# Experts taken in the order of their counts, the four smallest in jobs of 32 rows

## The diff under test

The keys 16 x count - e are sorted on VectorE in two rounds of eight; the low four bits of a key give the expert's place in the table. All loops go by rank. Ranks 0 to 11 run as before in jobs of 128 rows. Ranks 12 to 15 run in jobs of 32 rows: `xT` is the stationary operand, 32 columns wide, four chunks of the hidden dimension go to the four column strips of the array, the products are transposed back, the down matmuls again go to four strips, and a last matmul adds the strips. The weights of ranks 0 and 1 are loaded after the counts and ahead of the first rows, those of ranks 2 and 3 after the rows of rank 0.

```diff
@@ SyncE
-            for e in range(WBUFS):
-                load_expert(e, e)
-
+            sp.wait_ge(d_cnt, 1)
+            for rank in range(2):
+                load_expert(rank, rank)
             sp.wait_ge(s_scat, 16 * NT * TOPK)
-            sp.wait_ge(d_cnt, 1)
...
             sp.reg_mov(past, load_slots(0))
+            for rank in range(2, WBUFS):
+                load_expert(rank, rank)
             sp.reg_mov(latest, load_slots(1))
+            def load_quarters(rank):
+                e = first_row(rank)
+                n = quarters_of(sp, rank)
+                with sp.Fori(0, n) as j:
+                    sp.wait_ge(g_free, free)
+                    sp.reg_add(free, free, 1)
+                    sp.dma_start(xin[0:QW, :], xs[bass.ds(e * T + j * QW, QW), :]).then_inc(s_xin, 16)
+                return n
@@ GpSimd
-                pool.indirect_dma_start(ys[:, :], bass.IndirectOffsetOnAxis(ap=row_u[:, 0:1], axis=0), yout[:], None,
+                pool.indirect_dma_start(ys[:, :], bass.IndirectOffsetOnAxis(ap=row_u[0:rows, 0:1], axis=0), yout[0:rows, :], None,
                                         compute_op=ALU.add).then_inc(s_yst, 16)
@@ ScalarE
+            with act.Fori(0, quarters) as g:
+                for k, (chunks, w) in enumerate(BLOCKS):
+                    rows = QW * len(chunks)
+                    act.wait_ge(p_uq, g * 3 + (k + 1))
+                    act.activation(silu[0:rows, k, :], UQ[k][0:rows, 0:P], ACT.Silu).then_inc(a_sq, 1)
+                act.wait_ge(p_xT, large + g + 2)
+                act.copy(xT[:], XP[:, 0:P]).then_inc(a_xT, 1)
+                for k, (chunks, w) in enumerate(BLOCKS):
+                    act.wait_ge(p_tq, g * 3 + (k + 1))
+                    act.copy(hqT[:, k, 0:QW * len(chunks)], TQ[k][:, 0:QW * len(chunks)]).then_inc(a_tq, 1)
@@ VectorE
-            link(dve.tensor_tensor(steps_hit[:], TOT_P.unsqueeze(2).broadcast_to([P, E, NT]), slot_steps[:], ALU.is_gt))
-            link(dve.reduce_sum(cnt[:, 0:E], steps_hit[:], AX_X))
-            link(dve.reduce_sum(cnt[:, E:E + 1], cnt[:, 0:E], AX_X))
-            dve.tensor_copy(cnt_i[:], cnt[:]).then_inc(d_cnt, 1)
+            link(dve.scalar_tensor_tensor(out=ekeys[:], in0=TOT_P, scalar=16.0, in1=key_base[:], op0=ALU.mult, op1=ALU.subtract))
+            link(dve.max(sorted_keys[:, 0:8], ekeys[:]))
+            link(dve.match_replace(keys_left[:], sorted_keys[:, 0:8], ekeys[:], -1.0))
+            link(dve.max(sorted_keys[:, 8:16], keys_left[:]))
+            dve.tensor_copy(keys_i[:], sorted_keys[:])
+            dve.tensor_tensor(steps_hit[:], sorted_keys[:].unsqueeze(2).broadcast_to([P, E, NT]), slot_steps[:], ALU.is_gt)
+            link(dve.tensor_tensor(quarters_hit[:], sorted_keys[:, LARGE:E].unsqueeze(2).broadcast_to([P, WBUFS, T // QW]), quarter_steps[:], ALU.is_gt))
+            dve.tensor_scalar(cnt_i[:, E + 2:2 * E + 2], keys_i[:], E - 1, None, ALU.bitwise_and)
...
+            link(dve.reduce_sum(cnt[:, E + 1:E + 2], cnt[:, LARGE:E], AX_X))
+            dve.tensor_copy(cnt_i[:, 0:E + 2], cnt[:]).then_inc(d_cnt, 1)
...
+            with dve.Fori(0, quarters) as g:
+                for k, (chunks, w) in enumerate(BLOCKS):
+                    rows = QW * len(chunks)
+                    dve.wait_ge(a_sq, g * 3 + (k + 1))
+                    dve.tensor_mul(hq[0:rows, k, :], silu[0:rows, k, :], UQ[k][0:rows, P:2 * P]).then_inc(d_hq, 1)
+                dve.wait_ge(p_dq, g + 1)
+                dve.tensor_copy(yq[:], YP[:, 0:C]).then_inc(d_yq, 1)
+                dve.wait_ge(g_rows, large + g + 1)
+                dve.wait_ge(p_sq, g + 1)
+                dve.tensor_scalar(yout[0:QW, :], SQ[0:QW, :], w_cur[0:QW, 0:1], None, ALU.mult).then_inc(d_y, 1)
@@ TensorE
+            for buf in range(WBUFS):
+                n = quarters_of(pe, LARGE + buf)
...
+                with pe.Fori(0, n) as j:
+                    g = pe.snap(g0 + j)
+                    pe.wait_ge(a_xT, large + g + 1)
+                    for k, (chunks, _) in enumerate(BLOCKS):
+                        for half, u in ((0, wb1), (1, wb2)):
+                            for s, c in enumerate(chunks):
+                                c0, w = CHUNKS[c]
+                                ins = pe.matmul(UQ[k][s * QW:(s + 1) * QW, half * P:half * P + w], xT[:, 0:QW], u[:, buf, c0:c0 + w], start=True, stop=True)
+                        ins.then_inc(p_uq, 1)
+                    slot_xT((large + g) * 16 + 32)
+                    for k, (chunks, _) in enumerate(BLOCKS):
+                        rows = QW * len(chunks)
+                        pe.wait_ge(d_hq, g * 3 + (k + 1))
+                        pe.transpose(TQ[k][:, 0:rows], hq[0:rows, k, :], ident[0:rows, 0:rows]).then_inc(p_tq, 1)
+                    for k, (chunks, _) in enumerate(BLOCKS):
+                        pe.wait_ge(a_tq, g * 3 + (k + 1))
+                        for s, c in enumerate(chunks):
+                            w = CHUNKS[c][1]
+                            ins = pe.matmul(YP[s * QW:(s + 1) * QW, 0:C], hqT[0:w, k, s * QW:(s + 1) * QW], wb3[0:w, buf, c, :], start=(k == 0), stop=(c + 4 > FULL))
+                    ins.then_inc(p_dq, 1)
+                    pe.wait_ge(d_yq, g + 1)
+                    pe.matmul(SQ[0:QW, :], strip_sum[:], yq[:], start=True, stop=True).then_inc(p_sq, 1)
```

More of the change, by code:

```diff
@@ L39, in hybrid_block_kernel @@
     NG = len(BY_GROUP)
-    MAX_SLOTS = T * TOPK // P + E
+    LARGE = E - WBUFS
+    QW = P // 4
+    BLOCKS = [(range(0, 4), P), (range(4, 8), P), (range(8, FULL + 1), P)]
+    MAX_SLOTS = T * TOPK // P + LARGE
+    MAX_QUARTERS = T * TOPK // E * WBUFS // QW + WBUFS
     STRIPS, PARITIES, SW = 4, 2, C // 4
@@ L79, in hybrid_block_kernel @@
         YP, XP = bank[6], bank[7]
+        UQ = [bank[i][:, 0:2 * P] for i in range(3)]
+        TQ, SQ = [bank[i][:, 0:P] for i in (3, 4, 5)], bank[5][:, 2 * P:2 * P + C]
         FIN = [bank[i][:, 0:N] for i in (0, 1, 2, 3)]
@@ L93, in hybrid_block_kernel @@
         slot_steps = sb("slot_steps", [P, E, NT])
+        quarter_steps = sb("quarter_steps", [P, WBUFS, T // QW])
+        key_base = sb("key_base", [P, E])
+        strip_sum = sb("strip_sum", [P, QW])
+        ekeys, keys_left, keys_i = sb("ekeys", [P, E]), sb("keys_left", [P, E]), sb("keys_i", [P, E], I32)
+        sorted_keys = sb("sorted_keys", [P, E])
+        quarters_hit = sb("quarters_hit", [P, WBUFS, T // QW])
+        hq, hqT, yq = sb("hq", [P, 3, P]), sb("hqT", [P, 3, P]), sb("yq", [P, C])
         row_base2, rows_below = sb("token_row_base", [P, NT, TOPK]), sb("rows_below", [P, 1])
@@ L149, in hybrid_block_kernel @@
         steps_hit = sb("steps_hit", [P, E, NT])
-        cnt, cnt_i = sb("cnt", [P, E + 1]), sb("cnt_i", [P, E + 1], I32)
+        cnt, cnt_i = sb("cnt", [P, E + 2]), sb("cnt_i", [P, 2 * E + 2], I32)
         wb1, wb2 = sb("wb1", [C, WBUFS, H]), sb("wb2", [C, WBUFS, H])
@@ L190, in hybrid_block_kernel @@
         g_tob, g_pow = sem("pool_residual_bias"), sem("pool_rstd")
+        g_sum = sem("pool_strip_sum")
         g_free, g_rows, g_next = sem("pool_xin_free"), sem("pool_result_rows"), sem("pool_next_rows")
@@ L200, in hybrid_block_kernel @@
         p_xT, p_up, p_y = sem("pe_slot_xT"), sem("pe_up"), sem("pe_slot_y")
+        p_uq, p_tq, p_dq, p_sq = sem("pe_quarter_up"), sem("pe_quarter_hiddenT"), sem("pe_quarter_y"), sem("pe_quarter_sum")
         p_sup, p_sy, p_oT = sem("pe_shared_up"), sem("pe_shared_y"), sem("pe_outT")
@@ L205, in hybrid_block_kernel @@
         a_zk, a_zT, a_w = sem("act_rows_copied"), sem("act_zT"), sem("act_route_exp")
+        a_sq, a_tq = sem("act_quarter_silu"), sem("act_quarter_hiddenT")
         a_xT, a_silu, a_ssilu, a_oT = sem("act_slot_xT"), sem("act_silu"), sem("act_shared_silu"), sem("act_outT")
@@ L215, in hybrid_block_kernel @@
         d_cnt, d_tag, d_wm, d_wt = sem("dve_counts"), sem("dve_token_rows"), sem("dve_minus_max"), sem("dve_expert_shares")
+        d_hq, d_yq = sem("dve_quarter_hidden"), sem("dve_quarter_y")
         d_h, d_y, d_sh, d_acc, d_oT = sem("dve_hidden"), sem("dve_slot_y"), sem("dve_shared_hidden"), sem("dve_shared_sum"), sem("dve_outT")
@@ L224, in hybrid_block_kernel, with slots_of, quarters_of, load_expert @@
         block = ctx.enter_context(nc.Block())
-        def slots_of(eng, e):
-            return eng.value_load(cnt_i[0:1, bass.ds(e, 1)], min_val=1, max_val=NT)
+        def slots_of(eng, rank):
+            return eng.value_load(cnt_i[0:1, bass.ds(rank, 1)], min_val=1, max_val=NT)
+        def quarters_of(eng, rank):
+            return eng.value_load(cnt_i[0:1, rank:rank + 1], min_val=1, max_val=T // QW)
         @block.sync
         def _(sp):
-            def load_expert(e, buf):
-                sp.dma_start(wb1[:, buf, :], w1[e]).then_inc(s_wl[buf], 16)
-                sp.dma_start(wb2[:, buf, :], w2[e]).then_inc(s_wl[buf], 16)
+            def load_expert(rank, buf, e=None):
+                if e is None:
```

(110 more changed lines are left out.)

## The program it belongs to

```python
def _swiglu(x, w1, w2, w3):
    a = x @ w1                                   # 128 -> 1365
    return a * sigmoid(a) * (x @ w2) @ w3        # 1365 -> 128
gate_out = x @ gate_w + routing_bias             # 16 experts
top_v, top_i = top_k(gate_out, 4)
chosen = one_hot(top_i, 16).sum(axis=-2)
weights = softmax(where(chosen > 0, gate_out, NEG)) * chosen
out = _swiglu(x, sw1, sw2, sw3)                  # the shared expert
for e in range(16):
    out = out + _swiglu(x, w1[e], w2[e], w3[e]) * weights[..., e:e + 1]
```

## Where the time went without the edit

| what | value |
|---|---|
| time, median of 3 (lowest to highest) | 485.16 us (483.25 to 488.56) |
| the profiled execution: its time, its span | 488.24 us, 486.5 us |
| PE busy | 466.6 us (96%) |
| DVE, ACT, POOL busy | 194.8, 157.7, 147.3 us |
| jobs (`yout` written) | 41 |
| chain that ended last | PE 89%, DVE 6%, issue 2%, ACT 2%, DMA 1% |
| GB/s, highest of 40 slices at the start, and later | 415, 310 |

### Profiler output for the unedited kernel

One profiled execution on the slowest core, in us unless ns is written; L12 is line 12 of the kernel. 1 busy time (PEld: TensorE's weight loads), 2 busy tenths in 40 slices (PEclk: granted clock), 3 DMA queues, 4 the chain that ended last, 5 costly groups with the idle time before them and its releaser, 6 DMA issues.

```text
span 486.5 us, 12656 instructions
## 1 busy us (share of the span) xinstructions
PE 466.6 (96%) x4523; PEld 446.3 (92%) x4524; DVE 194.8 (40%) x547; ACT 157.7 (32%) x353; POOL 147.3 (30%) x374
## 2 busy tenths in 40 slices
PE   7989889999988999999999999999999999999997
PEld 6867668888888999999999999999999999999997
DVE  2656746665754323323233233232332332323322
ACT  1344344665543322223223222232232222322311
POOL 7051133412336032322323323223233232332330
PEclk9999699999999999999999999999999999999999
DMA  5999930000001011616111077691113498611103
GB/s 153 415 378 357 352 95 23 18 8 22 25 23 40 18 17 22 186 21 185 25 17 16 16 199 248 182 303 20 20 16 97 116 310 236 189 18 20 16 12 92
DMA packets 48250, 55.08 MB, mean 113 GB/s; under 512 B 4425, under 2 KB 42850, under 8 KB 47714
## 3 DMA queue, kind: packets, MB, share of 16 engines
q1 hardware_dynamic: 40762, 49.67, 30.8%
q0 software_dynamic: 6928, 4.82, 7.0%
q10 hardware_dynamic: 536, 0.26, 0.2%
HBM read 40.29 MB, written 14.45 MB: 113 GB/s over the span
## 4 chain that ended last, share of the span: by engine, by line
PE 89%; DVE 6%; issue 2%; ACT 2%; DMA 1%; SPq 0%; DVEq 0%; ACTq 0%
PE bank L1115 22%; PE lg L1108 16%; PE lg L1109 16%; PE bank L1108 6%; PE bank L1109 6%; PE bank L1146 3%; PE bank L1213 2%; PE lg L1171 2%; PE bank L1135 2%; PE lg L1193 2%; PE bank L1136 1%; DVE rs L794 1%; PE bank L1056 1%; PE bank L1094 1%; DVE mx L777 1%
## 5 line engine op out<-in xcount | busy, mean ns | idle before, releaser
L1108 PE MATMUL lg<-xT,wb 128*128 128x128 f32 x656 | 127.2, 275 | 0.4 <-ACT xT L622 0.4
L1109 PE MATMUL lg<-xT,wb 128*128 128x128 f32 x656 | 126.8, 275 | 0.0
L560 ACT ACTIVATE silu<-lg 128x512 f32<-128x512 f32 x88 | 52.5, 597 | 221.4 <-PE lg L1109 221.4
L856 DVE TENSOR_TENSOR hid<-silu,lg 128x512 f32<-128x512 f32 x88 | 60.5, 687 | 127.4 <-ACT silu L560 126.3
L1115 PE MATMUL bank<-wb,hid 128*128 128x128 f32 (+1 forms) x902 | 107.4, 275 | 0.0
L1115 PEld LDWEIGHTS bank<-wb,hid 128*128 128x128 f32 (+1 forms) x902 | 103.9, 192 | 0.0
L1108 PEld LDWEIGHTS lg<-xT,wb 128*128 128x128 f32 x656 | 99.5, 192 | 1.0 <-ACT xT L622 0.6
L1109 PEld LDWEIGHTS lg<-xT,wb 128*128 128x128 f32 x656 | 99.5, 192 | 0.0
L452 POOL DMA_INDIRECT sums_by_token<-yout,row_u x41 | 64.2, 1567 | 90.2 <-DVE yout L998 90.2
L998 DVE TENSOR_SCALAR yout<-bank,w_cur 128x128 f32<-128x128 f32 x41 | 14.4, 350 | 91.7 <-PE bank L1115 59.3
L1108 PE MATMUL bank<-xT,wb 128*128 128x128 f32 (+1 forms) x246 | 47.4, 274 | 0.0
(11 more groups left out here) (215 smaller groups left out, 548.9 us busy)
## 6 DMA issues: line engine op xcount, KB each, us to landing
wb<-in_L_ffn_w_dram SPq DMA_DIRECT2D x32, 682.5 KB
wb<-in_L_ffn_w_dram SPq DMA_DIRECT2D x16, 640.0 KB
rows_by_expert<-zk SPq DMA_DIRECT2D x4, 2080.0 KB, 14.4
xin<-rows_by_expert SPq DMA_DIRECT2D x42, 65.0 KB, 1.8
sb<-in_L_ffn_sw_dram SPq DMA_DIRECT2D x2, 682.5 KB
wb<-in_L_ffn_w_dram SPq DMA_DIRECT2D x16, 42.5 KB
sums_by_token<-yout,row_u POOLq DMA_INDIRECT x41, 3.3
sb<-in_L_ffn_sw_dram SPq DMA_DIRECT2D x1, 640.0 KB
```

The source lines that it names most:

```text
L560: return act.activation(silu[0:rows, chunks[0]:chunks[-1] + 1, :].rearrange("p k t -> p (k t)"), GA[k][0:rows, :], ACT.Silu)
L856: return dve.tensor_mul(hid[0:rows, lo:hi, :].rearrange("p k t -> p (k t)"), silu[0:rows, lo:hi, :].rearrange("p k t -> p (k t)"), GB[k][0 ...
L1108: pe.matmul(GA[k][0:rows, at:at + P], u1[:, c0:c0 + rows], rhs, start=True, stop=True)
L1109: ins = pe.matmul(GB[k][0:rows, at:at + P], u2[:, c0:c0 + rows], rhs, start=True, stop=True)
```

## Forecast, written ahead of the run

TensorE was taken as the limit, with 128-row jobs every 7.48 us. From 485.2 us, 7 us for the later start less 2 us gained on small jobs gave 490.2 us; predicted 490 us, range 481 to 499.

## Timing with the edit

The edit cost 5.2% of the run time.

The changed kernel took 512.27 us (median of four, 507.24 to 515.96) beside 484.23 us of the kernel before: a ratio of 1.052, 95% interval 1.043 to 1.061. It is slower by 28 us, where 5 us were forecast (490.2 against 485.2). The ratio leaves out the slowest of the four executions, 515.96 us, and by it the loss is 25 us. That slowest execution is the profiled one; its granted clock was 0.960 on the mean, that of the profiled execution before 0.989.

A forecast was written before the change was run, and what follows sets the result against it.

The forecast's parts named there:

- Five 32-row jobs in place of four of 128 rows: Four smallest experts: most hold 40 rows or fewer, so 4 jobs, 29.9 us, become about 5 jobs of 32 rows.
- The sort costs 1.3 us: After the counts end at 154.15 us, sorting the experts adds about 1.3 us before any expert is known.
- First job 7 us later: At the start: rows queue behind two experts' weights, 13.5 us at 303 GB/s; TensorE starts near 171 instead of 164 us.
- The sorted order itself moves no TensorE work: Over all jobs: running experts by rank changes nothing in TensorE's work; no time was entered for it.
- 27 to 30 us for five 32-row jobs: Four smallest experts: five jobs at 5.3 to 6 us replace 29.9 us, gain 0 to 3 us, summed as 2.
- The bound that the forecast named, the store of one result tile: In each 32-row job the single output tile stays: scaling, store, 3.3 us to landing, and copies make 5.3 us.

## Afterwards

### Why the prediction was wrong

Forecast were 490 us, range 481 to 499, slower by some 1%. Measured were 512.3 us beside 484.2. The direction was right, the size was not: of 28 us the forecast had 5.

**The main cause** is where the weight loads fall, and it has two parts of about the same size. The weights of the first experts now load only after the counts: with the four largest experts named in the code and their weights loaded early the kernel took 498.4 us, 13.9 us less (12 us by the ratios). The sorted order sets the loads of the small experts in a row: with early first weights and all jobs of 128 rows the kernel still took 496.3 us, 11.0 us more than before, and with the same jobs and bytes, but large and small experts dealt alternately, 487.7 us. The new job form is not a main cause: with late first weights and all experts in jobs of 128 rows the kernel took 508.3 us. With early first weights, 32-row jobs and no weight loads for the last four experts it took 484.7 us, the time before.

**Five 32-row jobs in place of four of 128 rows: right.** The smallest experts have 35, 22, 20 and 2 rows.

**The sort costs 1.3 us: nearly right.** The counts were ready 1.7 us later.

**First job 7 us later: the term was too small.** The first result came 12.0 us later in the profiled execution. The step up to TensorE's start was nearly right: it took up the first rows at 172.2 us instead of 163.8, 8.4 us later. Its parts were off against each other. The row load went out at 168.1 and not at 162.3 us, because issuing two experts' loads held SyncE for 9.3 us, where I had read 3.4 us an expert in a quiet stretch. The DMA engines in turn moved 360 GB/s from 160 to 170 us instead of the 303 I took (at which the two experts' 4.19 MB would need 13.8 us, not 13.5). The clock stood in the forecast at nothing: after the idle time the first matmuls ran at 1.2 GHz (granted clock 0.53 from 170 to 180 us), and the first job took 3.6 us longer. And I had ignored the weights of ranks 2 and 3, which now fall as a burst behind the rows of rank 0: two intervals between results took 19.5 us instead of 14.9.

**"The sorted order itself moves no TensorE work": the order was put at nothing, and this step failed.** It moves no matmul, but it moves weight loads. Every expert brings 2047 KB, whether it has 997 rows or 2. Sorted by count, nine one-job experts stand in a row, and where weights are still to come, each job shares the DMA engines with a whole expert's loads. A store of 128 rows then lands in 7.2 to 7.8 us instead of 3.3, and the next result waits for it, since there is one `yout` and one `row_u`. A single late store cost nothing here: before the change five intervals between results were over 8 us, shorter ones followed, and TensorE was busy without a gap. Six in a row are not made good: in sorted order with 128-row jobs results came 9.2 us apart instead of 7.48, and TensorE waited. The order by itself, with the same sort, costs 8.6 us (496.3 against 487.7 us). That engines which issue DMAs are not separate queues and that all DMAs interleave on the same 16 DMA engines is stated in the Trainium skill, "DMA: Bandwidth & Descriptors", "Issuing engines are not separate DMA queues"; the trace agrees, a store from GpSimd being slowed from 3.3 to 7.4 us by loads from SyncE.

**27 to 30 us for five 32-row jobs: the term was too small.** They took 36.7 us in the changed kernel, 6.8 us more than the four jobs that they replace, where a gain of 2 us was forecast. I had allowed up to 3.5 us more a job for loading weights and then summed with 5.3 to 6 us. The intervals were 8.6 (store late), 9.7 (rows queued behind two experts' weights), 6.9, 5.1 and 6.3 us; in the 9.7, the 6.9 and the 6.3 the clock was partly at 1.2 GHz (granted 0.60, 0.57 and 0.73). With early first weights and without the last experts' weights the five took 23.9 us, 4.8 each, less than the 5.3 forecast. The bound that the forecast named, the store of one result tile, was the last wait there; in the undisturbed 5.1 us interval of the changed kernel TensorE's own serial chain was the last wait.

**What stays open.** Taking loads away takes away their bytes and their place in SyncE's queue together. The trace names the landing store as the last wait of the one-job experts and no wait of TensorE for weights, but a second result tile, which would tell whether the bytes alone (2047 KB in 9.2 us, 228 GB/s) would pace the jobs soon after, was not tried. How the 12 to 14 us of the late first weights divide between late rows, burst and clock is read from one profiled execution, not from runs.

### What to carry to other kernels

When work is sorted by size and each item brings a fixed load, ask what the order does to the loads: small items in a row make a stretch in which each item waits on slowed DMAs, while a large item beside each small one hides it (8.6 us here with the work unchanged). A choice that depends on the data delays every load that hangs on it, and what was free at the start lands on the path, with the rows queued behind it and the clock fallen in the gap. Cut small jobs down only where nothing else bounds them: 32-row jobs were worth 3.5 us with no weights loading (484.7 against 488.1 us) and nothing with them (498.4 against 496.3 us, intervals that overlap).

### What the runs showed of the hardware that I had not expected

- A store of 64 KB by indirect DMA lands in 3.3 us where no weights are loading and in 7.2 to 7.8 us beside a stream of weight loads, though the DMA engines were busy for a share of 0.78 only and moved 237 GB/s, against the 415 of the page's start.
- The 44 matmul instructions up of a 32-row job took 1.50 us on four column strips, the 44 of a 128-row job about 5.1 us (453.07 to 458.19 us in the kernel after): 3.4 times. "TensorEngine Tiling (Array Packing)", "Theoretical Speedup", of the Trainium skill gives up to 4 times for a dimension of 32 or less; the trace stays a little under it. The whole job gained far less, 7.48 to 4.8 us.
- The last small weight load of an expert (42.5 KB) holds SyncE for 0.9 to 2.2 us where no other loads were issued just before its expert's, and for 2.2 to 4.9 us where they were.
